# A later second tile, four transpose banks and one alpha bank in the ramp of a fused layer

### What is the reference?

```python
xn = layernorm(x)                                  # x: 16 x 4096 x 1024, f32
# branch 1, per batch: h_mean over the 4096 rows -> params -> 64 x 64 matrix G, and one code of a codebook
lie_out = (xn[:, :, :64] @ G) @ omega_out_w.T + omega_out_b
y1 = rmsnorm(xn + omega_mix * lie_out + vq_mix * vq_contribution) * norm_w
# branch 2: FFN with binarized weights, alpha = mean |w| of a row
h  = gelu(xn @ (alpha1 * sign(w1)).T + b1)         # 1024 -> 4096
y2 = h @ (alpha2 * sign(w2)).T + b2                # 4096 -> 1024
out = x + y1 + y2
```

### What was edited?

- `LAG` goes from 6 to 7. Tile 1's turns come one step later (`TR_AT`), and so do the signs beyond the head (`signs_by`).
- Tile 1's eight turns go round four banks (3, 4, 5, 7) and not three (3, 4, 5); a row's turns then wait for the copies of the row two before.
- All alpha sums use bank 6; before they alternated between 6 and 7. Each sum waits for the read-out of the one before. Two of them come a step later (`ALPHA_AT`).
- VectorE's list in the ramp is reordered: copies of tile 1 and alphas earlier against the reductions.
- ScalarE prepares and copies the rows of tile 1 a step later.
- The chain of batch 1 begins at unit 1 of tile 7, not at unit 0.

```diff
-LAG = 6
+LAG = 7
-CHAIN_AT = {3: 1, 7: 0}
-TR_AT = {3: (0,), 4: (1,), 5: (2,), 6: (3,)}
+CHAIN_AT = {3: 1, 7: 1}
+TR_AT = {4: (0,), 5: (1,), 6: (2,), 7: (3,)}
-ALPHA_AT = {1: 0, 2: 1, 5: 2, 7: 3, 8: 4, 9: 5, 11: 6, 14: 7, 17: 8, 19: 9, 22: 10}
+ALPHA_AT = {1: 0, 3: 1, 6: 2, 7: 3, 8: 4, 9: 5, 11: 6, 14: 7, 17: 8, 19: 9, 22: 10}
...
     if i < 32:
-        return LAG + 4 + (8 * (i - LAG)) // 5
+        return LAG + 3 + (8 * (i - LAG)) // 5
...
-        return KB[(3, 4, 5, 0, 1, 2, 6, 7)[n]] if t == 0 else KB[3 + n % 3]
+        return KB[(3, 4, 5, 0, 1, 2, 6, 7)[n]] if t == 0 else KB[(3, 4, 5, 7)[n % 4]]
...
-                if t == 1 and n >= 3:
-                    jj = (n - 3) // 2
-                    if tr_by_act(1, jj):
-                        t_.wait_ge(act_tr, tr_count(1, jj, True) - 1 + (n - 3) % 2)
+                if t == 1 and j >= 2:
+                    if tr_by_act(1, j - 2):
+                        t_.wait_ge(act_tr, tr_count(1, j - 2, True) - 1 + hf)
                     else:
-                        t_.wait_ge(dve_tr, tr_count(1, jj, False) - 1 + (n - 3) % 2)
+                        t_.wait_ge(dve_tr, tr_count(1, j - 2, False) - 1 + hf)
...
-                if q >= 2:
-                    t_.wait_ge(dve_al, q - 1)
+                if q >= 1:
+                    t_.wait_ge(dve_al, q)
...
-                    mm = t_.matmul(KB[6 + q % 2][:, w - a: w - a + 1], wab[:, 128 * e: 128 * (e + 1)], ones128[:, 0:1],
+                    mm = t_.matmul(KB[6][:, w - a: w - a + 1], wab[:, 128 * e: 128 * (e + 1)], ones128[:, 0:1],
...
-            v.tensor_scalar(alpha1[:, a: b], KB[6 + q % 2][:, 0: b - a], 1.0 / D, None,
+            v.tensor_scalar(alpha1[:, a: b], KB[6][:, 0: b - a], 1.0 / D, None,
...
         red(1)
         stats(4)
+        alpha(0)
         stats(5)
-        alpha(0)
         red(2)
         red(3)
         stats(6)
+        alpha(1)
         stats(7)
-        alpha(1)
+        copy_tr(1, 0)
         red(4)
         red(5)
-        copy_tr(1, 0)
+        copy_tr(1, 2)
+        alpha(2)
         red(6)
-        alpha(2)
         red(7)
-        copy_tr(1, 2)
         red(8)
+        alpha(3)
         red(9)
-        alpha(3)
+        alpha(4)
         accum(0)
         red(10)
         red(11)
-        alpha(4)
         accum(1)
         for q in range(6, 11):
             for i in range(*ALPHA_G[q]):
                 red(i)
-            alpha(q - 1)
+                if i == 12:
+                    alpha(5)
+            if q > 6:
+                alpha(q - 1)
...
-        rows(1, 0)
         for i in range(32 + LAG):
...
-            if i < 3:
-                rows(1, i + 1)
-            if i in (3, 5):
-                copy_tr(1, i - 2)
-            if i == 7:
+            if i < 4:
+                rows(1, i)
+            if i in (4, 6):
+                copy_tr(1, i - 3)
+            if i == 8:
                 head(0)
```

### Where does the old version spend its time?

The page is one execution under the profiler, slowest core; times in us unless marked ns, Lnnn a source line. Parts: engine busy times, 40 slices in busy tenths (PEclk is TensorE's granted clock), DMA queues, the critical chain, the costliest instruction groups (busy, mean ns, idle before and its releaser), DMA issues.

```text
span 1877.7 us, 24640 instructions; the slowest of 8 cores (1872.0 to 1877.7 us)
## 1 busy us (share of the span) xinstructions
PE 1836.6 (98%) x8528; PEld 898.1 (48%) x8528; DVE 838.4 (45%) x1073; ACT 686.6 (37%) x857; POOL 224.0 (12%) x483
## 2 busy tenths in 40 slices
PE   5999999999999999999999999999999999999998
PEld 2544445454454544444445454444545445454453
DVE  6757355464455455476214234435344443223232
ACT  5775014032150523505225053452524426043240
POOL 2000134101213122000000000101011010000000
PEclk9999999999999999999999999999999999999999
DMA  8847466495416345284321315526154260403101
GB/s 274 214 145 235 110 161 171 124 245 129 157 29 174 102 117 164 46 229 136 78 79 32 103 57 110 138 51 152 46 136 111 57 147 12 134 23 79 57 1 45
DMA packets 114769, 216.34 MB, mean 115 GB/s; under 512 B 65733, under 2 KB 65830, under 8 KB 114650
## 3 DMA queue, kind: packets, MB, share of 16 engines
q1 hardware_dynamic: 102554, 171.55, 33.7%
q0 software_dynamic: 12096, 43.22, 8.2%
HBM read 158.12 MB, written 41.94 MB: 107 GB/s over the span
## 4 chain that ended last, share of the span: by engine, by line
PE 93%; DMA 2%; DVE 2%; issue 1%; DVEq 0%; ACT 0%; SPq 0%; POOL 0%; ACTq 0%; POOLq 0%
PE K L593 44%; PE K L609 44%; PE K L708 2%; PE K L624 1%; PE K L625 1%; DMA wreg<-w2t 1%; DMA wreg<-w1t 1%; DMA wreg<-opwz 1%; DMA out<-zbuf 0%; PE K L720 0%; DVE wreg L808 0%; PE K L697 0%; DVE preb L849 0%; PE K L574 0%; PE K L676 0%
## 5 line engine op out<-in xcount | busy, mean ns | idle before, releaser
L609 PE MATMUL K<-s2T,g 128*128 128x512 fp8e4 x3904 | 851.2, 379 | 0.5 <-DVE tmp L824 0.4
L593 PE MATMUL K<-xn_a,s1T 128*128 128x512 bf16 x3840 | 848.1, 380 | 3.4 <-ACT g L1090 2.2
L593 PEld LDWEIGHTS K<-xn_a,s1T 128*128 128x128 fp8e4 x3840 | 434.9, 113 | 401.6 <-issue 10.0
L1090 ACT ACTIVATE g<-K,b1c_s,alpha 128x512 bf16<-128x512 f32 x512 | 395.6, 776 | 618.4 <-PE K L593 612.2
L609 PEld LDWEIGHTS K<-s2T,g 128*128 128x128 bf16 x3904 | 381.5, 98 | 463.0 <-issue 6.3
L824 DVE SCALAR_TENSOR_TENSOR tmp<-K,alpha 128x512 f32<-128x512 f32 x96 | 66.3, 691 | 308.3 <-PE K L609 308.1
L838 DVE TENSOR_TENSOR preb<-preb,K 128x512 f32<-128x512 f32 x64 | 43.9, 686 | 295.8 <-PE K L625 295.8
L849 DVE SCALAR_TENSOR_TENSOR preb<-preb,rstd,gamma_rep 128x1024 f32<-128x1024 f32 x64 | 82.0, 1281 | 169.0 <-POOL rstd L470 169.0
L1108 ACT ACTIVATE xnb<-xbr,stt 128x1024 bf16<-128x1024 f32 x56 | 68.1, 1238 | 136.6 <-DMA xbr<-x 87.1
L1141 ACT ACTIVATE preb<-zbuf,stt 128x1024 f32<-128x1024 f32 x48 | 59.4, 1237 | 132.9 <-DMA zbuf<-x 124.8
L477 POOL DMA_DIRECT2D out<-zbuf x55 | 31.2, 567 | 522.9 <-DVE zbuf L832 470.4
(11 more groups left out here) (157 smaller groups left out, 730.0 us busy)
## 6 DMA issues: line engine op xcount, KB each, us to landing
pring<-x SPq DMA_DIRECT2D x75, 512.0 KB, 4.8
xbr<-x SPq DMA_DIRECT2D x56, 512.0 KB, 5.9
out<-zbuf POOLq DMA_DIRECT2D x55, 512.0 KB, 3.1
wreg<-opwz SPq DMA_DIRECT2D x64, 384.0 KB, 5.8
zbuf<-x SPq DMA_DIRECT2D x48, 512.0 KB, 5.0
wreg<-w2t SPq DMA_DIRECT2D x32, 512.0 KB, 4.6
wreg<-w1t SPq DMA_DIRECT2D x16, 512.0 KB, 6.4
out<-pring POOLq DMA_DIRECT2D x16, 512.0 KB, 5.9
```

What stands on the lines that cost most here:

```text
L593: mm = t_.matmul(bank[:, :], s1v[:, m, :, c], src[:, 512 * c: 512 * (c + 1)], start=(c == 0), stop=(c == 7))
L609: mm = t_.matmul(bank[:, :], gsrc[:, 512 * k + 128 * j: 512 * k + 128 * (j + 1)], s2T[:, D * k + 512 * hf: D * k + 512 * (hf + 1)], start= ...
L1090: s.activation(g_of(t)[:, 512 * m: 512 * (m + 1)], KB[q % 3][:, :], AF.Gelu, bias=b1c[:, m: m + 1], scale=alpha1[:, m: m + 1]).then_inc(ac ...
```

### How fast was the old version?

| | |
|---|---|
| time, median of 3 runs | 1876.9 us (lowest 1876.77) |
| the profiled execution: time, span of the slowest core | 1879.2 us, 1877.7 us |
| TensorE matmul busy | 1836.6 us (98%) |
| VectorE, ScalarE busy | 838.4 us (45%), 686.6 us (37%) |
| granted clock of TensorE, mean of a core | 0.995 to 0.998 |

### Did it help?

Faster: a run takes 0.58% less time than it did.

The changed kernel takes 1868.4 us (median of 18 runs); the kernel before, measured beside it, takes 1878.4. The ratio is 0.9942, with a 95% interval of 0.9922 to 0.9962: 0.6% less time. The ratio counts one run of the kernel before at 1902.9 us; without it eleven runs at 1876.7 to 1879.3 us stand against sixteen at 1867.5 to 1870.2, a gain of 9 us or 0.5%.

A forecast was written before the change was run, and what follows sets the result against it. TensorE is busy for 98% of the span, so reordering can only win back its idle time and slow stretches. Chain, head and end of the ramp: 1876.9 - 4.2 - 4.5 - 2.0 = 1866.2 us, range 1859 to 1875.

The forecast's parts named there:

- chain of batch 1: Tile 7: one output unit of work ahead of the chain's first step removes TensorE's whole 4.2 us wait.
- head of the ramp: Tile 1's turns: four banks and earlier copies remove the 5.0 us copy wait, part of the gelu wait stays; net 4.5 us.
- The end of the ramp: Last part of the ramp: signs of w2 due a step later, fewer loads hold up a gelu; 2 of 4.1 us.
- The way to a longer time: Ramp: VectorE's reordered list delivers alphas late, each one-bank exchange is exposed; the ramp loses 13 us, ending at 1886 us.

### Why the time came out as predicted, and where the steps were wrong

The prediction was 1866 us, 0.6% less, and the kernel takes 1868.4, 0.5 to 0.6% less than before (ratio 0.9942, 0.9922 to 0.9962). That the total is right is partly luck: the gain at the chain was larger than said and made up for a gain at the head of the ramp that did not come.

**The main cause of the gain: the chain of batch 1 a unit later.** Before, TensorE waited 4.2 us at tile 7 for VectorE to finish the parameters; a unit of the second product now fills that time. The prediction named this wait and took it whole, which was right, but it took nothing else. At the end of the wait the granted clock fell to half on all eight cores, and what of this lay behind the wait cost 1.7 to 3.0 us more, 2.2 in mean. The stretch of tiles 7 and 8 lost 6.4 us (238.7 to 232.3, mean of the cores); with the later chain alone put into the kernel before it lost 5.8 us and the time fell by 0.4% (ratio 0.9962, 0.9946 to 0.9978). The mis-sized term is the 4.2 us, which measured 5.8 to 6.4, and 6.5 in the mean span of the cores over all runs (1873.4 to 1867.0 with the later chain alone). The Trainium skill's page "TensorE: Matmul & The Clock Gate", section "Why this matters for your kernels", advises against long idle gaps between bursts of matmuls, as TensorE then goes back to half rate; the trace agrees here, with a clock of 0.58 over the 4 us behind the wait of 4.2 us.

**The end of the ramp.** The prediction said that signs of w2 due a step later would hold up fewer gelus, and gave this 2 of 4.1 idle us. The mechanism was right: ScalarE's wait for loads of w2 fell from 13.9 us on the slowest core before to 4.3 us on the slowest core after. Between these two profiled executions the stretch from the 40th block to the second product fell from 48.0 to 43.2 us in mean, to one value on all cores, while before it lay between 46.1 and 50.8. With the later signs alone that stretch fell to 43.1; with all of the change but the old signs it was back at 48.1. In time the later signs are worth less than these 4.8 us: as the only edit they gave 0.14% (ratio 0.9986, 0.9976 to 0.9996) and 2.4 us in the mean span of the cores over all runs (1873.4 to 1871.0), close to the 2.0 said. The stretch differs by execution where the signs come early: in mean it took 45.4 us in the run with the later chain alone, which leaves it untouched. Put back to the old signs, the whole change lost 4.9 us of mean span (1864.3 to 1869.2), so the later signs matter more beside the other edits; why was not tried.

**The head of the ramp.** This is the step that failed: four banks and an earlier copy were to free 4.5 of 8.4 us of idle time. The 5.0 us wait for VectorE's copies did go, as said, and yet the first 39 blocks took 87.4 us and not 86.8. The next link took over. ScalarE copies every second row, and the change moved its two copies of tile 1 a step down, behind gelus that wait for an alpha. The prediction kept part of a wait for the third alpha's gelu, but not the copy that stands behind that gelu. TensorE waited 1.8 and 2.3 us for the copies, and the clock fell to half on seven of eight cores; on the eighth, with the same waits, the head took 84.0 us, so the clock cost over 3 us. With the two copies put ahead of the gelus, and nothing else altered, the head took 82.1 us with the clock up on every core, and the kernel 1864.0 us. So the order of ScalarE's list kept TensorE from gaining here. How much the fourth bank adds to that order is open, as the order was not tried with three banks.

**The way to a longer time.** The prediction feared that each exchange through the one alpha bank would be exposed and cost 13 us. It was not: TensorE waited 1.2 us in all ahead of alpha sums, for VectorE's reductions, against 1.0 before. An alpha read late did reach TensorE, but through ScalarE's list.

The sum in the terms of the prediction, between the two profiled executions: chain -4.2 said, -6.4 measured; head -4.5 said, +0.6 measured; tail -2.0 said, -4.8 measured; -10.7 against -10.6, and -0.6 more at the start and the end. This close match owes something to a long execution of the kernel before. Over all runs the mean core gained 9.1 us: the later chain alone gives 6.5 and the later signs alone 2.4, which leaves 0.2 for the banks, VectorE's list and the larger lag together, if the parts add up. They do not quite: beside the old signs these other edits cost 2.2 us (1867.0 with the later chain alone, 1869.2 with all but the later signs).

### What carries over to other kernels?

Price a wait of TensorE as its length plus what the clock loses behind it (here 4.2 and 2.2 us), and read that from the stretch after the wait, not from the stretch that holds it. Before counting a removed wait as won, follow the next engine's list in order: a copy or a gelu that TensorE needs is only as early as the instruction that stands ahead of it. Where loads from memory set a stretch, its length can differ by core and by execution (here 46.1 to 50.8 us by core), and moving the need for the data later makes it steady as well as shorter (43.2 on all). Before pricing a stretch by one profile, set its span beside the spans of all runs: here the profiled execution was 1.6 us long, and the gain of the later signs read from it came out twice too large.

### What did the runs show of the hardware?

The clock also fell where TensorE waited for nothing that the trace shows. With the later chain alone put into the kernel before, on core 0, it was at half right behind the chain's last step, whose float32 matmuls of 512 columns took 1.0 to 1.1 us a pair. TensorE is busy without a gap in all three stretches below (the stretch and its length; busy us and instructions of TensorE, its weight loads, VectorE, ScalarE and GpSimd; TensorE's granted clock; DMA share; GB/s):

```profile
926.00:929.00 3.00, 3.00 (x12) 1.15 (x11) 0.69 (x1) 0.00 (x0) 0.00 (x0) 1.00 0.89 266
929.00:932.00 3.00, 3.00 (x8) 0.55 (x7) 0.80 (x2) 0.00 (x0) 0.00 (x0) 1.00 0.65 261
932.00:936.00 4.00, 4.00 (x12) 1.45 (x11) 1.17 (x2) 0.00 (x0) 0.00 (x0) 0.57 0.00 0
```

Four of eight cores did this in that run and one of eight with the whole change, at 1.7 us each. Behind the same step for batch 0, near 473 us, three cores did with the later signs alone put into the kernel before, and none before or with the whole change. Why it takes some cores and not others was not tried.
